# Filler matmuls in the head, a copy moved to ScalarE and six normalisations moved to GpSimd

**Trace summary.** How to read it: one execution, slowest core, us unless ns; L and a number is a source line. 1 busy time by engine, 2 the same in 40 slices (tenths; PEclk the granted TensorE clock), 3 DMA queues, 4 the chain that set the end, 5 groups by cost and what they waited for, 6 DMA issues and landing times.

```text
span 311.0 us, 6199 instructions
## 1 busy us (share of the span) xinstructions
PE 284.1 (91%) x1940; PEld 227.4 (73%) x1940; DVE 239.8 (77%) x585; ACT 210.7 (68%) x549; POOL 135.0 (43%) x220
## 2 busy tenths in 40 slices
PE   6697999999999999999999978899899989999970
PEld 6686877778777878778786745768677768888850
DVE  3898697858468774777675398687969999999986
ACT  3756677867568874777765495469498768788920
POOL 2796395443244342254242667230248335326011
PEclk9979999999999999999999999999999999999996
DMA  6910400000000000000000010202041412311201
GB/s 215 394 43 0 135 4 2 0 2 0 2 0 0 0 0 0 0 0 0 0 0 2 6 63 0 70 1 70 0 140 34 133 49 91 135 34 50 62 26 67
DMA packets 7763, 14.22 MB, mean 46 GB/s; under 512 B 944, under 2 KB 1968, under 8 KB 7744
## 3 DMA queue, kind: packets, MB, share of 16 engines
q1 hardware_dynamic: 7456, 13.67, 13.0%
q10 hardware_dynamic: 288, 0.32, 0.3%
HBM read 13.43 MB, written 0.56 MB: 45 GB/s over the span
## 4 chain that ended last, share of the span: by engine, by line
PE 52%; DVE 25%; issue 10%; ACT 8%; POOL 2%; DMA 1%; DVEq 1%; SPq 0%; ACTq 0%; POOLq 0%
PE Rb L613 21%; PE Ob L666 9%; PE Tb L653 9%; DVE QK L952 8%; PE S L641 7%; ACT V L583 4%; DVE tmp L1244 3%; DVE QK L1234 2%; DMA V<-in_wq 1%; PE S L613 1%; DVE st L957 1%; POOL Pr L315 1%; ACT Pr L469 1%; DVE acc L1250 1%; DVE xn L974 1%
## 5 line engine op out<-in xcount | busy, mean ns | idle before, releaser
L315 POOL TENSOR_SCALAR Pr<-Pr,rden 128x256 f32<-128x256 f32 x128 | 59.0, 482 | 90.4 <-DVE rden L1051 90.4
L469 ACT ACTIVATE Pr<-S,nm 128x256 f32<-128x256 f32 x128 | 58.8, 479 | 0.0
L583 ACT ACTIVATE V<-S,cols_sb 128x512 f32<-128x512 f32 x64 | 43.2, 676 | 17.6 <-DVE QK L952 9.2
L952 DVE TENSOR_TENSOR QK<-V,QK 128x512 fp32r<-128x512 f32 x64 | 49.0, 798 | 6.8 <-ACT QK L589 6.5
L613 PE MATMUL S<-xn2T,wk_s 128*128 128x512 f32 x192 | 47.2, 394 | 0.3 <-ACT V L583 0.3
L879 PE MATMUL Tb<-QK,wk_s 128*128 128x512 f32 x180 | 44.6, 394 | 3.0 <-DVE QK L952 3.0
L879 PEld LDWEIGHTS Tb<-QK,wk_s 128*128 128x128 f32 x180 | 33.2, 188 | 12.0 <-DVE QK L952 3.2
L613 PEld LDWEIGHTS S<-xn2T,wk_s 128*128 128x128 f32 x192 | 35.5, 188 | 8.8 <-ACT V L583 1.4
L1039 DVE TENSOR_REDUCE mx<-S 128x4 f32<-128x1024 f32 x32 | 39.1, 1222 | 2.2 <-PE S L641 0.8
L589 ACT ACTIVATE QK<-V 128x512 fp32r<-128x512 f32 x56 | 35.4, 632 | 2.8
L653 PE MATMUL Tb<-ident,Pr 128*128 128x128 f32 x256 | 33.7, 274 | 3.4 <-POOL Pr L315 3.4
(11 more groups left out here) (167 smaller groups left out, 445.9 us busy)
## 6 DMA issues: line engine op xcount, KB each, us to landing
Wraw<-in_w_t SPq DMA_DIRECT2D x16, 256.0 KB, 3.5
Pr<-cw_scratch SPq DMA_DIRECT2D x16, 256.0 KB, 3.3
Wraw<-in_wv SPq DMA_DIRECT2D x2, 512.0 KB, 8.1
PT<-in_wk SPq DMA_DIRECT2D x1, 768.0 KB, 6.5
acc<-in_wout SPq DMA_DIRECT2D x1, 512.0 KB, 9.3
V<-in_wq SPq DMA_DIRECT2D x1, 384.0 KB, 5.1
x_sb<-in_x SPq DMA_DIRECT2D x1, 384.0 KB, 6.8
yT<-in_ctx_t SPq DMA_DIRECT2D x1, 384.0 KB, 7.8
```

Source lines behind the costliest of these rows:

```text
L315: last = pool.tensor_scalar(Pr[:, p % 2, h, q, :], Pr[:, p % 2, h, q, :], rden[:, p % 4, h * QT + q:h * QT + q + 1], 1.0, ALU.mult, ALU.mult)
L469: last = act.activation(Pr[:, p % 2, h, q, :], S[:, p % 2, h, q * M:(q + 1) * M], ACT.Exp, bias=nm[:, p % 4, i:i + 1], scale=SCALE, accum_ ...
L583: act.activation(Hf[:, f, :], Hb[f], ACT.Gelu, bias=b1_sb[:, bass.ds(2 * FC * k + place(k, i)[0] * FC + f, 1)]).then_inc(gelu_done, 1)
L952: return dve.tensor_tensor(dst, full, hi.bitcast(F32), ALU.subtract)
```

**Timings so far.**

- time, median of 3 runs: 314.6 us (314.53 to 317.62)
- the profiled execution: 313.25 us, span 311.0 us
- PE matmul busy: 284.1 us (91%)
- VectorE (DVE) busy: 239.8 us (77%)
- ScalarE (ACT) busy: 210.7 us (68%)
- GpSimd (POOL) busy: 135.0 us (43%)
- granted TensorE clock, mean: 0.987
- chain that ended last: PE 52%, DVE 25%, issue 10%, ACT 8%, POOL 2%

**Reference program.**

```python
def reference(x, ctx, Wq, Wkv, null_kv, Wout, ...):
    # attention; _layernorm(x) has no scale or bias here
    q = heads(_layernorm(x) @ Wq) * DH ** -0.5
    k, v = heads of (ctx @ Wkv); null_kv[0], null_kv[1] put in front
    attn = softmax(q @ k.T)
    y = layernorm((attn @ v) @ Wout) * ln_scale + ln_bias
    x = x + y
    # experts
    h = _layernorm(x)
    logits = h @ router_w.T + router_b         # top 2 of 8, softmax
    for e in range(8):
        out += cw[e] * (gelu(h @ w1[e].T + b1[e]) @ w2[e].T + b2[e])
    x = x + layernorm(out + h) * ln_w + ln_b
```

**Change tried.** The six normalisations of the tiles 2 to 7 leave VectorE's program and stand in GpSimd's, right behind its computation of their rstd and ahead of its second low part of the context. The copy of `NW` out of PSUM leaves VectorE's program and stands in ScalarE's, behind the high part of the second half of wv and ahead of the exponentials of unit 1. In TensorE's program the fillers behind the first transposes become nine instead of six, and three, five and eight new ones, which write bank `Ob`, stand ahead of the first scores, behind them, and behind the first null key scores.

```diff
@@ -161,6 +161,7 @@
         ld_wq, ld_wk, ld_wv = ([sem(f"ld_{n}{h}") for h in range(2)] for n in ("wq", "wk", "wv"))
         ident_ok, const_ok = sem("ident_ok"), sem("const_ok")
         var_ok, rstd_ok, xn_ok = sem("var_ok"), sem("rstd_ok"), sem("xn_ok")
+        xn_ok_pool = sem("xn_ok_pool")
         xnT_mm, xnT_hi, xnT_lo = sem("xnT_mm"), sem("xnT_hi"), sem("xnT_lo")
         wq_hi, wq_lo, wk_hi, wk_lo, wv_hi, wv_lo = (sem(n) for n in ("wq_hi", "wq_lo", "wk_hi", "wk_lo", "wv_hi", "wv_lo"))
         ctx0_hi, ctx0_lo, ctx1_hi, ctx1_lo, wout_hi, wout_lo, ctxV_ok = (
@@ -328,6 +329,10 @@
             ctx_part(0)
             pool.wait_ge(var_ok, 2)
             pool.tensor_tensor(rstd[:, QT:TILES], ve[:, QT:TILES], mhalf[:, QT:TILES], ALU.pow).then_inc(rstd_ok, 1)
+            pool.wait_ge(rstd_ok, 2)
+            for t in range(QT, TILES):
+                pool.tensor_scalar(xn[:, t, :], x_sb[:, t, :], mv[:, t, 0:1], rstd[:, t:t + 1],
+                                   ALU.subtract, ALU.mult).then_inc(xn_ok_pool, 1)
             ctx_part(1)
             scale(0, 0)
             wv_part(1)
@@ -505,6 +510,8 @@
             qk_part(0, 4, lead_banks[4])
             qk_part(0, 5, lead_banks[5])
             wv_part(1)
+            act.wait_ge(nw_mm, 1)
+            act.activation(NW[:, :], Rb[0:HEADS, 0:DIM], ACT.Copy).then_inc(nw_sb, 1)
             exps(0, 1, 1)
             qk_part(0, 6, lead_banks[6])
             xnT_part(1)
@@ -671,7 +678,10 @@
 
                 (g0, g1), bank = XPARTS[i]
                 for t in range(QT * g0, QT * g1):
-                    pe.wait_ge(xn_ok, t + 1)
+                    if t < QT:
+                        pe.wait_ge(xn_ok, t + 1)
+                    else:
+                        pe.wait_ge(xn_ok_pool, t - QT + 1)
                     last = pe.transpose(bank[:, (t - QT * g0) * P:(t - QT * g0 + 1) * P], xn[:, t, :], ident[:, :])
                 last.then_inc(xnT_mm, 1)
 
@@ -682,25 +692,28 @@
                                     [[xnT[:, r, t * P:(t + 1) * P] for r in range(2)]], [[NK_s[:, r, :] for r in range(2)]])
                 last.then_inc(ns_mm, 1)
 
-            def keep_busy(n):
+            def keep_busy(n, bank=Rb):
 
                 for _ in range(n):
-                    pe.matmul(Rb[:, 0:P], ident[:, :], ident[:, :], start=True, stop=True)
+                    pe.matmul(bank[:, 0:P], ident[:, :], ident[:, :], start=True, stop=True)
 
 
             pe.wait_ge(ident_ok, 2)
             keep_busy(10)
             x_transposed(0)
-            keep_busy(6)
+            keep_busy(9)
             pe.wait_ge(wq_lo, 1)
             pe.wait_ge(xnT_lo, 1)
             pe.wait_ge(ctx0_lo, CK)
             pe.wait_ge(wk_lo, 1)
             for c in range(2):
                 qk(0, c, lead_banks[c])
+            keep_busy(3, Ob)
             scores(0, 0, 0)
+            keep_busy(5, Ob)
             pe.wait_ge(nk_lo, 1)
             null_keys(range(QT))
+            keep_busy(8, Ob)
             pe.wait_ge(wq_lo, 2)
             pe.wait_ge(wk_lo, 2)
             qk(0, 2, lead_banks[2])
@@ -1075,12 +1088,9 @@
             statistics(x_sb[:, QT:TILES, :], list(range(QT, TILES)), EPS_PRE)
             qk_part(0, 2, lead_banks[2])
             qk_part(0, 3, lead_banks[3])
-            normalized(range(QT, TILES), 2)
             maxima((0, 1), (0, 0))
             qk_part(0, 4, lead_banks[4])
             qk_part(0, 5, lead_banks[5])
-            dve.wait_ge(nw_mm, 1)
-            dve.tensor_copy(NW[:, :], Rb[0:HEADS, 0:DIM]).then_inc(nw_sb, 1)
             qk_part(0, 6, lead_banks[6])
             xnT_part(1)
             qk_part(0, 7, lead_banks[7])
```

**Forecast.** It took the chain of waits as almost all VectorE from 13.8 to 28.0 us, then TensorE without a break. Idling removed (1.8 us) plus 0.3 from the fillers gave 2.1 us: 312.5 us, range 311.2 to 314.2.

**After the run.** New time over old: 1.0069, so slower.

The changed kernel takes 316.68 us (median of 22 runs, 313.98 to 318.23), the kernel before 314.49 us (22 runs). The ratio is 1.0069, with a 95% interval of 1.0047 to 1.0091: 2.2 us slower. Two executions, one of the kernel with the fillers of before (316.62 us) and one of the kernel without the hold (316.89 us), count as a slower state and are left out of the ratios, though not of the medians.

A forecast was written before the change was run, and what follows sets the result against it.

The forecast's parts named there:

- The copy and the normalisations off VectorE free the transposes of x, 1.8 us: At TensorE's transposes of x (28.03 us): with both pieces off VectorE, the 1.8 us of idling ahead are gained.
- GpSimd takes about 0.25 to 0.3 us for a 128x128 tile: GpSimd's moved normalisations: price per tile, from half its 128x256 scale; four tiles ready by 23.4, well ahead of the transposes.
- Its own next pieces ... end the first scale near 28, no later than before: GpSimd's pieces behind the normalisations: pushed back by some 1.8 us, yet the first scale ends near 28, no later.
- The eight fillers in a row cost 1.0 us: TensorE's half-clock stretch, 15.9 to 19.3 us: fillers cost 1.0 us; third and fourth projections win about 1.0; net gain 0.3.
- It lasts, as the chain behind the head is TensorE's: Behind the head: the whole 2.1 us gain remains, as TensorE is the chain and the next unit's exponentials end earlier.
- The way to the other side: Head: clock falls anyway, eight fillers take 2 us, GpSimd over 1 us a tile, transposes after 28.03; about 315.5 us.

The follow-up runs named there:

- the kernel without the hold: The changed kernel with den and its three neighbours computed column by column, a pointer scalar replacing the second tensor, reciprocal right behind den: 313.81 us, ratio 0.9984.

**Why the prediction was wrong.**

The prediction was 312.5 us (311.2 to 314.2), 2.1 us faster; measured were 316.68 us, ratio 1.0069 (1.0047 to 1.0091), 2.2 us slower.

**The main cause of the loss is where GpSimd's other work ended up.** The six normalisations took 4.68 us of GpSimd and pushed its second low part of wv from 28.43 to 32.34 us. That stood in front of the second unit's scale (the multiplication of its probabilities by the reciprocals of their sums), and it held VectorE's small addition `den`, on which the scale waits, for 3.10 us. So the scale came at 35.59 us instead of 33.08, TensorE idled 1.17 us ahead of the transposes of those probabilities, and its granted clock fell to 0.50 (1.2 GHz) from 38 to past 44 us. With the low part moved behind that scale and all of the change kept, the kernel took 312.21 us, ratio 0.9891 (0.9845 to 0.9937): 4.5 us less than the changed kernel. With the lateness left as it was and five filler calls in the gap, the clock stayed up and it took 313.94 us, 2.7 us less than the changed kernel and the same as the kernel before (ratio 1.0008, 0.9984 to 1.0032). So the lateness alone uses up the gain, and the half clock behind the gap makes the loss. The other 1.8 of the 4.5 us were not taken apart: the transposes came at 37.48 us against 35.34 with the low part moved, which is 1.3 us of lateness counted from the first projection, and 0.8 us of a first projection that started later in the profiled execution.

Point by point:

- **The copy and the normalisations off VectorE free the transposes of x, 1.8 us.** Right as to the wait: they came 16.1 us after the first projection in place of 18.05. But it was the copy that freed them: with the copy alone on ScalarE they came 16.1 us after it too, and the kernel took 313.87 us, ratio 0.9962 (0.9929 to 0.9995). What the six normalisations add there is the removal of two short waits (0.57 and 0.77 us): the first product of values came 19.1 us after the first projection, against 20.5 with the copy alone and 20.8 before. The copy was put at 24.8 us, ahead of its own input, which ended at 24.97 us before; it was made at 26.14 us, and nothing hung on this.
- **"GpSimd takes about 0.25 to 0.3 us for a 128x128 tile".** This is the step that failed first. It was scaled from a 128x256 tile with one pointer scalar (0.48 us). The tile with two pointer scalars took 0.79 us, 4.68 for six in place of 1.8.
- **"Its own next pieces ... end the first scale near 28, no later than before."** That was said of the first unit's scale, which ended at 32.40 us. It had slack, and its lateness cost nothing. The step that failed is that the look at GpSimd's program ended there: the pieces behind it, the low part of wv and the second scale, were 3.9 and 2.5 us late, and the second scale is waited for.
- **The eight fillers in a row cost 1.0 us.** They took 2.03: each call leaves two matmuls in the trace, and "1.50 for twelve" was the price of six calls. The clock was kept at 1.00 from 15 to 19 us, as said, but this gained nothing: from the first projection to the null value product TensorE took 13.07 us before and 13.11 after. The fillers' own time took what the clock gave.
- **The three more fillers ahead of the first projection** had no term in the sum, and the price of fillers was read where they ran fast (twelve matmuls in 1.50 us). In three of the five profiles with nine filler calls there, the 18 matmuls took 3.5 to 3.7 us and the first projection began 0.83 to 1.05 us after its last input, against 0.14 us in the kernel before. In the other two they took 2.17 us and delayed nothing. What this is worth in the time was not measured apart.
- **"It lasts, as the chain behind the head is TensorE's."** The step that turned the sign. That TensorE was the last wait before told nothing of what GpSimd would be once it was late. Before, the second scale ended at 34.93 us, 1.9 us ahead of the transposes that need it; that was all the room there was.
- **The way to the other side** had GpSimd over 1 us a tile and the transposes of x late. GpSimd was the right engine, the wrong consumer was named. Its 2 us for the eight fillers came true.

The normalisations back on VectorE, with fillers and copy kept, gave 314.79 us, ratio 0.9983 (0.9955 to 1.0011). The fillers of before, with the other two parts kept, gave 312.84 us, ratio 0.9937 (0.9898 to 0.9976). So the fillers' share in the loss is seen only together with the normalisations: without the new fillers the gap was 0.67 us in place of 1.17 in the traces, and the granted clock was low from about 38.4 to 41.9 us in place of 38 to past 44. In another kernel, with GpSimd as changed and `den` not held, it stayed at 1.00 behind a gap of 0.68 us. What decides between the two was not settled.

The Trainium skill, in "SBUF — State Buffer", section "SBUF: two separate sides", describes the port pair that VectorE and GpSimd share as an exclusive lock: a VectorE operation with two SBUF inputs and a GpSimd operation that reads SBUF keep each other out. The traces agree as to who is held: the addition of two SBUF tensors took 3.10 us and ended with GpSimd's low part, and the same sums with a pointer scalar in place of the second tensor took 0.56 us for all four columns, from 32.24 us, while GpSimd's scale and then the same low part (from 32.50 us) ran. By the same section of the Trainium skill the lock goes to whichever starts first, for one instruction. The traces add what happened at the seams: `den` came at 32.08 us, while GpSimd's first scale (30.54 to 32.40 us) still ran, and it was held through all four operations of the low part behind it, which follow each other without a gap.

**What to carry to other kernels.**

When work moves to an engine that seems to have time, follow that engine's program past the first consumer: write down for each later piece when it ends, when it is waited for, and how much room lies between, and price the moved piece from a row of its own form. Put work that is needed late behind work that is waited for soon: here one such swap was worth 4.5 us, more than twice what the change was meant to bring. A gap of a microsecond in TensorE's work can cost more by the clock behind it than by itself (here 2.7 us behind a gap of 1.17), so a new short wait is worth filling or removing even where the sum calls it small.

**What was not expected of the hardware.**

- GpSimd took 0.79 us for 128x128 elements with two pointer scalars and 0.48 us for 128x256 with one. The two also differ in their operations (a subtraction and a multiplication against two multiplications); which of this makes the price was not tested.
- A VectorE addition of 128x4 elements was held for 3.10 us (3.13 and 2.58 in two other kernels) by four back-to-back GpSimd operations of about 0.7 us, and not let in between them.
- The clock's answer to a gap of about 0.7 us is not fixed: behind 0.67 us of idling in one kernel's trace the granted clock fell to 0.50, and behind 0.68 us in another's it stayed at 1.00.
- The same filler calls run at different paces from one profile to the next. The six calls ahead of the first projection took 1.50 us in one kernel's profile (12 matmuls, 0.12 us each) and 2.77 us in two others (0.23 each); nine calls took 2.17 us in two profiles and 3.52 to 3.72 us in three. In the profile with 3.72 us the granted clock is shown as 0.50 from 8 to 11 us. Fillers can themselves delay what follows: in the changed kernel's profile the first projection began 0.8 us after its inputs were ready at 10.24 us.
